# Router logits of a mixer, attention and expert block: eight rows over 256 tokens, copied and turned, in place of token-stationary products

**Trace summary.** One profiled execution on the slowest core, in us unless ns is written; L12 is line 12 of the kernel. 1 busy time (PEld: TensorE's weight loads), 2 busy tenths in 40 slices (PEclk: granted clock), 3 DMA queues, 4 the chain that ended last, 5 costly groups with the idle time before them and its releaser, 6 DMA issues.

```text
span 138.6 us, 3008 instructions; the slowest of 8 cores (137.5 to 138.6 us)
## 1 busy us (share of the span) xinstructions
PE 129.4 (93%) x1002; PEld 100.2 (72%) x1002; DVE 107.7 (78%) x314; ACT 77.8 (56%) x175; POOL 46.6 (34%) x73
## 2 busy tenths in 40 slices
PE   6989999999999779988899999999999999999990
PEld 2457797898896425455789677587898889888870
DVE  0659399989989898989799999588796777235982
ACT  3143998872675879765336876777254524444320
POOL 7303001200211166003013110388878645963000
PEclk9999999999999999999999999999999999999999
DMA  4899999920000000000000000000000000100102
GB/s 122 197 291 303 329 331 335 339 106 0 0 0 5 0 0 0 0 7 0 0 0 5 0 0 0 5 0 2 5 2 2 0 5 0 38 0 5 38 0 76
DMA packets 3678, 8.83 MB, mean 64 GB/s; under 512 B 560, under 2 KB 2224, under 8 KB 3664
## 3 DMA queue, kind: packets, MB, share of 16 engines
q1 hardware_dynamic: 3376, 8.41, 19.3%
q10 hardware_dynamic: 288, 0.23, 0.5%
HBM read 8.12 MB, written 0.52 MB: 62 GB/s over the span
## 4 chain that ended last, share of the span: by engine, by line
PE 73%; DVE 16%; ACT 5%; issue 3%; POOL 1%; DVEq 0%; ACTq 0%; POOLq 0%
PE bank_a L916 12%; PE bank_b L916 12%; PE bank_c L1256 10%; PE bank_b L945 5%; PE bank_d L1059 4%; PE bank_d L1256 3%; DVE mx L1707 3%; PE bank_a L945 3%; PE bank_b L1158 2%; PE bank_a L1158 2%; DVE work L1487 2%; DVE st L1524 2%; PE bank_d L985 2%; ACT work L702 1%; PE bank_c L945 1%
## 5 line engine op out<-in xcount | busy, mean ns | idle before, releaser
L461 POOL TENSOR_TENSOR work<-work 128x256 f16<-128x256 f32 x23 | 16.3, 718 | 20.5 <-ACT work L739 12.7
L1256 PE MATMUL bank_c<-wfd_h,work 128*128 128x256 f16 x84 | 17.6, 273 | 0.0
L454 POOL TENSOR_TENSOR work<-work 128x256 f32<-128x256 f32 x17 | 13.6, 815 | 9.6 <-ACT work L723 8.6
L739 ACT ACTIVATE work<-work 128x256 f16<-128x256 f32 x27 | 11.0, 413 | 8.2 <-PE bank_d L1256 3.1
L412 POOL TENSOR_TENSOR rs<-rs,power 128x1 f32<-128x1 f32 x12 | 6.8, 569 | 24.2 <-DVE rs L1534 24.2
L732 ACT ACTIVATE work<-bank_b 128x256 f32<-128x256 f32 x14 | 5.3, 381 | 11.1 <-PE bank_b L916 11.1
L916 PE MATMUL bank_b<-work,wfg_h 128*128 128x256 f16 x56 | 10.7, 273 | 0.8 <-ACT work L713 0.7
L1801 DVE SCALAR_TENSOR_TENSOR work<-work,bank_a 128x256 f32<-128x256 f32 x14 | 5.9, 420 | 6.3 <-ACT work L732 6.2
L916 PE MATMUL bank_a<-work,wfg_h 128*128 128x256 f16 x56 | 10.7, 273 | 0.0
L916 PE MATMUL bank_a<-work,wfu_h 128*128 128x256 f16 x56 | 10.7, 273 | 0.0
L916 PE MATMUL bank_b<-work,wfu_h 128*128 128x256 f16 x56 | 10.7, 273 | 0.0
(11 more groups left out here) (228 smaller groups left out, 367.5 us busy)
## 6 DMA issues: line engine op xcount, KB each, us to landing
stage<-in_wfg SPq DMA_DIRECT2D x2, 896.0 KB, 13.3
stage<-in_wfu SPq DMA_DIRECT2D x2, 896.0 KB, 14.8
stage<-in_wfd SPq DMA_DIRECT2D x2, 896.0 KB, 14.2
wqkv<-in_wqkv SPq DMA_DIRECT2D x2, 256.0 KB, 5.8
out_y<-x SPq DMA_DIRECT2D x4, 128.0 KB, 2.1
x_in<-in_x SPq DMA_DIRECT2D x3, 128.0 KB, 5.7
wgate<-in_wgate SPq DMA_DIRECT2D x1, 272.0 KB, 6.9
wqkv<-in_wqkv SPq DMA_DIRECT2D x2, 128.0 KB, 4.5
```

Source lines behind the costliest of these rows:

```text
L454: pool.tensor_tensor(ff_w[k % 2][i], src, wx[i], ALU.mult).then_inc(weighted.sem, 1)
L461: pool.tensor_tensor(hid_l[k % 2][i], hidden(i, k), hid_h[k % 2][i], ALU.subtract).then_inc(hid_low.sem, 1)
L739: act.activation(hid_h[k % 2][i], hidden(i, k), ACT.Copy).then_inc(hid_high.sem, 1)
L1256: ins = pe.matmul(down_columns(i, t), h[k % 2][i][:, tile(t)], w[:, k, :], start=first and (t == 0 or i == BLOCKS - 1), stop=last, skip_gr ...
```

**Old kernel.**

| | before |
|---|---|
| time, median of 3 | 140.19 us (140.06 to 140.44) |
| time of the profiled execution | 140.38 us |
| its span, slowest core (cores: 137.5 to 138.6) | 138.6 us |
| TensorE (PE) busy | 129.4 us, 93% |
| VectorE (DVE) busy | 107.7 us, 78% |
| ScalarE (ACT) busy | 77.8 us, 56% |
| GpSimd (POOL) busy | 46.6 us, 34% |
| chain that ended last | PE 73%, DVE 16%, ACT 5%, issue 3%, POOL 1% |
| granted TensorE clock, all 40 slices | 9 tenths or more |

**Computes.**

```python
x = x + mixer(layernorm(x), ...)               # gated recurrence, 16 heads, output projection
x = x + cross_attention(layernorm(x), ctx, ctx)  # 32 query heads, 8 key heads
h = layernorm(x).reshape(-1, 256)
# the part that is changed:
logits = h @ gate_weight.T                     # gate_weight is 8 x 256: one logit for each expert
scores = softmax(logits, axis=-1)
topk_w, topk_i = group_limited_topk(scores)    # 2 of 8 experts, taken from 2 of 4 groups
wmat = (one_hot(topk_i, 8) * topk_w[..., None]).sum(axis=1)
# what uses it:
g, u = einsum('th,nfh->ntf', h, gate_w), einsum('th,nfh->ntf', h, up_w)
e = einsum('ntf,nhf->nth', silu(g) * u, down_w)
x = x + einsum('nth,tn->th', e, wmat) + (silu(h @ sh_gate_w.T) * (h @ sh_up_w.T)) @ sh_down_w.T
```

**Modification.** The product has the router's weights stationary (eight columns) and 256 tokens moving, so that it gives eight rows over the tokens; a ScalarE copy (`keep_logits`) brings them from the accumulator to a buffer, and two float32 transposes (`turn_logits`) put them where softmax reads them. All lists behind the head of the kernel are ordered anew. The diff, cut to its core:

```diff
+        logit_rows = [span[0:EXPERTS, :] for span in part(1280, TOK)]
...
+        logit_row_ps, logits_kept = signal("logit_row_ps"), signal("logits_kept")
...
+            def keep_logits(i):
+                act.wait_ge(*logit_row_ps.at(i, 1))
+                act.activation(logit_rows[i][:, :], bank_d[i][0:EXPERTS, 0:TOK], ACT.Copy).then_inc(logits_kept.sem, 1)
...
                 pe.wait_ge(*ht_high.at(i, 1))
                 pe.wait_ge(*ht_low.at(i, 1))
+                product(bank_d[i][0:EXPERTS, 0:TOK], chunks(wrt, slice(0, EXPERTS)),
+                        chunks((ht_h[i], ht_l[i]), slice(0, TOK))).then_inc(logit_row_ps.sem, 1)
+
+            def turn_logits(i):
+                pe.wait_ge(*logits_kept.at(i, 1))
                 for t in range(TT):
-                    ins = product(bank_d[i][:, EXPERTS * t:EXPERTS * (t + 1)], chunks((ht_h[i], ht_l[i]), tile(t)),
-                                  chunks(wrt, slice(0, EXPERTS)))
+                    ins = pe.transpose(bank_d[i][:, EXPERTS * t:EXPERTS * (t + 1)], logit_rows[i][:, tile(t)],
+                                       ident[0:EXPERTS, 0:EXPERTS])
                 ins.then_inc(logit_ps.sem, 1)
...
# ScalarE's list, attention of block 0 (the rounding of expert weights is weight_high)
+            weight_high(5)
+            decay_gate(1, 1)
+            weight_high(6)
             mem_squares(1, 0)
             keys_transposed(1)
             mem_squares(1, 1)
-            weight_high(4)
+            weight_high(7)
             queries_high(0, 0)
-            weight_high(5)
             queries_high(0, 1)
-            widen_mem(1)
             output_gate(1, 0)
             output_gate(1, 1)
-            weight_high(6)
+            widen_mem(1)
+            keys_again(0)
             maxima_transposed(0, 0)
             exps(0, 0)
             exps(0, 1)
-            weight_high(7)
             exps(0, 2)
             exps(0, 3)
             maxima_transposed(0, 1)
+            values_out(0, 0)
             exps(0, 4)
...
# VectorE's list, the same stretch
+            scale_mem(1, 0)
+            scale_mem(1, 1)
             maxima(0, 6)
             maxima(0, 7)
             weight_low(4)
             weight_low(5)
             weight_low(6)
-            scale_mem(1, 0)
             weight_low(7)
...
# TensorE's list, mixer and first expert chunks of block 0
             project_gamma(1, 1)
+            project_og(0, 0)
             center_out(0, 0)
             center_out(0, 1)
             sum_out(0, 0)
             sum_out(0, 1)
-            project_og(0, 0)
             project_og(0, 1)
-            warm_keys(1, 1)
             warm_out(0, 1)
...
             turn_h(0)
             gate_up(0, 0)
+            router_logits(0)
             spread_out(1)
             gate_up(0, 1)
-            router_logits(0)
+            turn_logits(0)
             project_out(1)
...
# and of block 1
+            down(0, 9)
             router_logits(1)
+            up(1, 8)
             gate_up(1, 0)
-            down(0, 9)
+            turn_logits(1)
```

More of the change, by code:

```diff
@@ L504, in _ @@
             hidden_low(0, 6)
+            norm3_rstd(1, 0)
             hidden_low(0, 7)
+            norm3_rstd(1, 1)
             weigh(0, 8)
-            norm3_rstd(1, 0)
-            norm3_rstd(1, 1)
+            weigh(0, 9)
             hidden_low(0, 8)
-            weigh(0, 9)
+            hidden_low(0, 9)
             weigh(0, 10)
-            hidden_low(0, 9)
             hidden_low(0, 10)
             weigh(0, 11)
+            weigh(0, 12)
             hidden_low(0, 11)
-            weigh(0, 12)
             weigh(0, 13)
@@ L521, in _ @@
             hidden_low(1, 1)
+            weigh(1, 3)
             hidden_low(1, 2)
-            weigh(1, 3)
+            hidden_low(1, 3)
             weigh(1, 4)
-            hidden_low(1, 3)
             weigh(1, 5)
             hidden_low(1, 4)
+            weigh(1, 6)
             hidden_low(1, 5)
-            weigh(1, 6)
             weigh(1, 7)
@@ L751, in _ @@
             conv_activation(0, 1)
+            keep_queries(0)
+            spread_decay()
+            query_squares(0)
             halve_biases()
-            keep_queries(0)
-            query_squares(0)
-            scale_weights()
[L756 to L764, removed]
+            key_squares(0)
+            keep_x(1, 0)
+            first_tap(1, 0)
+            keys_values(0)
+            input_gate(0, 0)
+            keep_x(1, 1)
+            input_gate(0, 1)
+            widen_mask()
+            first_tap(1, 1)
+            weight_high(0)
+            weight_high(1)
+            scale_weights()
+            keep_keys(0)
             conv_activation(1, 0)
[L766 to L769, removed]
+            keys_values(1)
+            key_squares(1)
+            conv_activation(1, 1)
             decay_gate(0, 0)
-            weight_high(1)
             decay_gate(0, 1)
-            conv_activation(1, 1)
+            weight_high(2)
             keys_transposed(0)
-            weight_high(2)
-            keys_values(1)
             mem_squares(0, 0)
@@ L779, in _ @@
             input_gate(1, 0)
-            key_squares(1)
+            weight_high(3)
+            input_gate(1, 1)
+            query_squares(1)
+            weight_high(4)
             keep_queries(1)
-            query_squares(1)
-            input_gate(1, 1)
-            weight_high(3)
             out_squares(0, 0)
@@ L813, in _ @@
             maxima_transposed(0, 1)
+            values_out(0, 0)
             exps(0, 4)
             exps(0, 5)
-            values_out(0, 0)
+            values_out(0, 1)
             exps(0, 6)
-            values_out(0, 1)
             exps(0, 7)
             values_out(0, 2)
+            values_out(0, 3)
             out_squares(1, 0)
-            values_out(0, 3)
+            router_high()
             keep_out(1, 0)
@@ L829, in _ @@
             expert_tanh(0, 0)
+            keep_logits(0)
             expert_tanh(0, 1)
@@ L832, in _ @@
             expert_high(0, 0)
+            weight_high(9)
             expert_tanh(0, 2)
-            weight_high(9)
+            weight_high(10)
             expert_tanh(0, 3)
             queries_high(1, 0)
-            expert_tanh(0, 4)
             expert_high(0, 1)
             queries_high(1, 1)
-            keys_again(1)
+            expert_tanh(0, 4)
             expert_high(0, 2)
             expert_tanh(0, 5)
-            weight_high(10)
+            keys_again(1)
+            maxima_transposed(1, 0)
             expert_tanh(0, 6)
-            maxima_transposed(1, 0)
             exps(1, 0)
             exps(1, 1)
+            exps(1, 2)
             expert_tanh(0, 7)
-            exps(1, 2)
             exps(1, 3)
@@ L858, in _ @@
             exps(1, 6)
+            exps(1, 7)
+            values_out(1, 1)
             expert_high(0, 4)
-            values_out(1, 1)
             expert_tanh(0, 9)
-            exps(1, 7)
+            values_out(1, 2)
+            values_out(1, 3)
             expert_high(0, 5)
[L864 to L867, removed]
             expert_high(0, 6)
             expert_high(0, 7)
+            expert_tanh(0, 10)
             expert_tanh(0, 11)
+            weight_high(11)
             expert_high(0, 8)
+            h_transposed(1)
             expert_tanh(0, 12)
-            h_transposed(1)
             expert_high(0, 9)
@@ L876, in _ @@
             expert_high(0, 10)
+            keep_logits(1)
             expert_tanh(1, 0)
@@ L880, in _ @@
             expert_tanh(1, 1)
+            expert_tanh(1, 2)
             expert_high(0, 12)
-            expert_tanh(1, 2)
             expert_high(0, 13)
             expert_high(1, 0)
-            expert_high(1, 1)
             expert_tanh(1, 3)
             expert_tanh(1, 4)
-            expert_high(1, 2)
+            expert_high(1, 1)
             expert_tanh(1, 5)
             weights_spread(1)
+            expert_high(1, 2)
+            expert_tanh(1, 6)
             expert_high(1, 3)
+            expert_tanh(1, 7)
             expert_high(1, 4)
-            expert_tanh(1, 6)
             expert_high(1, 5)
-            expert_tanh(1, 7)
             expert_tanh(1, 8)
+            expert_tanh(1, 9)
             expert_high(1, 6)
-            expert_tanh(1, 9)
+            expert_tanh(1, 10)
             expert_high(1, 7)
-            expert_tanh(1, 10)
             expert_high(1, 8)
@@ L1288, in _ @@
             project_ig(0, 1)
+            sum_keys(0)
             project_k(1, 0)
-            sum_keys(0)
             project_gamma(0, 0)
+            project_gamma(0, 1)
+            center_keys(0)
             project_k(1, 1)
-            center_keys(0)
-            project_gamma(0, 1)
             sum_queries(0)
@@ L1304, in _ @@
             project_v(1, 0)
+            project_gamma(1, 0)
             project_v(1, 1)
@@ L1319, in _ @@
             spread_out(0)
+            warm_keys(1, 1)
             spread_keys(1)
@@ L1330, in _ @@
```

(184 more changed lines are left out.)

45 lines of the change are left out of this document (17 added, 28 removed).

**Predicted.** TensorE was taken to bound the kernel from the first expert chunk to shortly before the end; +1.16 - 0.3 - 0.3 - 0.2 = +0.36 us gave 140.55 us, predicted as 140.5 us, range 139.3 to 141.5.

**Outcome.** Slower: a run takes 2.4% more time than it did.

The changed kernel takes 143.77 us (median of 4 runs, 143.32 to 144.14) against 140.31 us for the kernel before (4 runs, 140.06 to 140.92): a ratio of 1.0239, interval 1.0213 to 1.0264. It is slower by 3.46 us, where 0.36 us more were forecast, and the time lies outside the range given. The profiled execution took 144.14 us, with a span of 142.3 us.

The account below looks back on a forecast made before the run.

Parts of the forecast that it names:

- three terms, each a gain: New order: 0.3 us from rounding ahead of block 0's attention, 0.3 us idle TensorE time filled, about 0.2 us for a dummy.
- a gain of 0.2 us for leaving the path: In the mixer, one dummy product leaves the path, giving back about 0.2 us.
- The router: +1.16 us for both calls: Router calls in TensorE's stream: 0.86 us in place of 0.28 us, so +0.58 us a block and +1.16 us for both.
- 0.3 for a rounding moved ahead of the attention: Weight rounding between two exponentials of block 0, 1.06 us, goes ahead of the attention; 0.3 us of it counted as gain.
- 0.3 us of idle time was to be filled: Of TensorE's 0.91 us idle from 64 to 76 us, earlier work of block 1 may fill 0.3 us.

**Why the prediction was wrong.**

**The main cause.** Most of the loss is a fall of TensorE's clock that the new order brought into the attention of block 0. Three dummy products had stood between the second and the third scores by row (attention products whose maxima VectorE has to take before the next of them can start); the new order has two of them ahead of the second scores and one ahead of the first. TensorE then waited 1.45 us at a stretch for VectorE's maxima, where it had waited 0.70 us, and behind that wait the granted clock of part of the cores fell from 1.00 to 0.50, on the slowest core until about 59 us. All eight profiled cores had the wait and five fell, so the wait makes a fall likely and not certain; over four executions 15 of 32 cores fell. Filling the wait with six dummy products brought the ratio to the kernel before from 1.0239 (1.0213 to 1.0264) to 1.0079 (1.0035 to 1.0123), with no fall on any of 32 cores. That is 2.2 of the 3.46 us, won back by adding work. One execution of the changed kernel gives the same by itself: from the first scores to the first expert product a core that kept its clock needs 19.45 us and the slowest core 21.69 us, 2.24 us more.

**What the rest is.** The expert phase tells it, from the first expert product to the last product, since it is the same within 0.03 us on every core of a kernel. It takes 68.67 us in the kernel before, 70.60 us in the changed kernel, and 69.50 us with the new order and the old router: 1.10 us for the router and 0.83 us for the order. From that goes the 0.54 us that the new order gains ahead of the experts (19.45 in place of 19.99 us), so the order itself costs 0.29 us. With the fall it is 2.24 + 1.10 + 0.29 = 3.63 us, against 3.46 us measured. By the ratios, with the wait filled, the old router in place of the new one brought 1.0079 to 1.0024 (0.9993 to 1.0055), 0.8 us. So about two thirds of the loss are the clock, about a quarter to a third the router, and a small rest the order's own cost.

**The step that failed: the new order was counted only as a gain, with nothing for the clock.** The sum for the new order had three terms, each a gain, and none for TensorE's clock in the attention; the three moved dummies did not enter it at all, and another dummy product was booked as a gain of 0.2 us for leaving the path. A dummy product's place in the list is what it is there for. The full change takes three calls away from between the second and third scores, and the trace before showed 0.70 us of waiting left at that place with three dummies in it, 0.22 us each by the distance of their starts. The sum 0.70 + 3 x 0.22 = 1.36 us would have been the wait without them; 1.45 us was measured, and 1.39 us when only those three products were moved in the kernel before. There 7 of 16 cores fell, against 4 of 40 in the kernel before beside it; the time of its two executions alone says nothing (ratio 1.0101, 0.9992 to 1.0211). How likely a fall is behind such a wait could not be read from the kernel before.

**The router: +1.16 us for both calls.** The direction was right and the size too small. Six products with 256 moving columns were put at 0.66 us and took 0.84 us of the stream, because about 0.1 us lies empty at either end of the group. Two float32 transposes were put at 0.20 us and took 0.31 us. The new form costs 1.15 us a block instead of 0.30 us, so +1.70 us for both. What arrives at the end depends on what stands around it: 2.27 us in the expert phase with the new router alone in the old order (one execution), 1.10 us in the new order with its wait filled.

The old form was about as cheap as the prediction took it: twelve products of eight columns in 0.30 us, 25 ns each. The Trainium skill, in TensorE: Matmul & The Clock Gate, section Back-to-back issue gap, gives about 25 ns as the least distance between small products, and this case's trace agrees.

**The gains of the new order: 0.3 + 0.3 + 0.2 us.** Ahead of the experts 0.5 us was counted, 0.3 for a rounding moved ahead of the attention and 0.2 for the dummy, and 0.54 us came. That the two agree is in part luck: the dummy product, `warm_keys(1, 1)`, does not leave TensorE's list but stands three calls further on, and neither term was run by itself. In the expert phase 0.3 us of idle time was to be filled. There the order cost 0.83 us instead, with the old router and the same 644 products. A wait of 0.26 us for a ScalarE result, which the kernel before did not have, is one part; the rest lies in the distances between products and was not traced to single calls.

**The time.** At full clock the changed kernel is 0.54 us shorter ahead of the experts and 1.93 us longer in them, +1.39 us. The mean spans of cores that kept their clock say 1.0 to 1.3 us (139.2 against 137.9 to 138.15 us), and with the wait filled 1.41 us (139.56 against 138.15 us, on one chip). The forecast of +0.36 us would have missed that part by about 1 us. The rest is the clock, and it is paid in full because the slowest of eight cores makes the time.

**What stays open.** Putting the three dummies back between the second and third scores of the new order left 1.14 us of waiting there and 0.60 us ahead of the second scores; 12 of 24 cores still fell, but none as deeply, and the ratio was 1.0208 (1.0138 to 1.0277). So the dummies' old place is not enough in the new order. Of the longer waits, 0.44 us comes from one VectorE copy between the maxima, which took 0.73 us in that kernel and 0.29 us in the kernel before. How much waiting, at which distance, is harmless was not found out, nor why, of eight cores with the same wait, some fall and others don't.

**What to carry to other kernels.**

When a diff moves dummy products that keep TensorE's clock, look up the wait that each one stands in, add the length of the dummy to the wait in the trace, and price a fall of the clock there, not only the dummy. In a kernel timed by its slowest core, a fall that hits one core in three is in nearly every run (11 of 32 cores here, and all four executions), so read the granted clock of all cores and compare the cores that kept it apart from those that didn't. To compare a stage, take the time between two marks on one core and not the place of one mark in the span: cores of one execution reach the same product up to about 1 us apart. Here these two readings, with the runs that change one thing at a time, gave 3.63 us of parts for a loss of 3.46 us. An operation turned from many short products into few long ones should be priced by the distance between starts, with the gap at either end of the group.

**What the runs showed of the hardware.**

The same changed program on eight cores got a full clock on some and a fall on others: 17 of 32 cores kept 2.4 GHz, 4 had a fall, 11 the deeper one, with mean spans of 139.2, 140.45 and 141.8 us, and different cores from run to run. The kernel before had a fall too on 11 of 112 cores. At 1.2 GHz core 2 did 38 products from 52 to 58 us where core 7 did 66. The Trainium skill says in TensorE: Matmul & The Clock Gate, section What's actually happening, that "the default state is throttled, and activity releases the throttle", and that the chip's look at activity isn't tied to the start of a kernel. The traces fit both: with the wait filled 2 of 88 cores fell (new and old router together), in place of 15 of 32, and of eight cores with the same wait five fell and three did not.

The first product with eight stationary columns behind products with 128 started about 0.1 us late, and so did the first product with 128 behind the group: 0.84 us for six, where six with 128 stationary columns take 0.66 us.

A VectorE copy of 64x512 float16 took 0.29 us, but 0.73 us on all 16 profiled cores of the two kernels in which a GpSimd instruction started 0.17 to 0.18 us behind the start of the copy ahead of it. Where the GpSimd instruction started 0.29 us behind it, the copies took 0.29 us and the GpSimd instruction 0.68 us in place of 0.62 us. The two were not separated by an experiment.
